# Self-attention of a decoder layer: transposes of four heads side by side in three PSUM banks, copied bank by bank ahead of the next group's exponentials

### What is the reference?

```python
qkv = x @ Wqkv.T
q, k, v = jnp.split(qkv, 3, axis=-1)           # to [b, 16 heads, 256, 8]
q = cos * q + rotate_half(q) * sin
k = cos * k + rotate_half(k) * sin
scores = jnp.einsum('bhqd,bhkd->bhqk', q, k) / math.sqrt(DH)
scores = jnp.where(causal, scores, -jnp.inf)
attn = jax.nn.softmax(scores, axis=-1)
out = jnp.einsum('bhqk,bhkd->bhqd', attn, v)
return out.transpose(0, 2, 1, 3).reshape(b, t, d) @ Wo.T
```

### What does the change do?

The twelve transposes of a group (4 heads x 3 blocks) are laid side by side over banks 4, 5 and 6, four to a bank, and are issued in a function of their own ahead of the scores of group g+1 (or of the next batch's projection). ScalarE copies three whole banks of 512 columns, in place of four times 384, and does so ahead of the exponentials of group g+1. The transposes no longer wait for a copy of their own group.

```diff
-            def sa_outputs(b, g):
+            def sa_turn_group(b, g):
+
                 group = b * SG + g
                 for h in range(GH):
                     pe.wait_ge(sa_exp, GH * group + h + 1)
-                    if h >= 2:
-
-                        pe.wait_ge(sa_pTc, GH * group + h - 1)
                     for c in range(3):
-                        last = turn(psum[:, 4 + h % 2, c * P:(c + 1) * P], s_sa[:, g % 2, h, c * P:(c + 1) * P])
-                    last.then_inc(sa_pT, 1)
-                pe.wait_ge(sa_pTc, GH * group + GH)
+                        i = 3 * h + c
+                        last = turn(psum[:, 4 + i // 4, i % 4 * P:(i % 4 + 1) * P], s_sa[:, g % 2, h, c * P:(c + 1) * P])
+                        if i % 4 == 3:
+                            last.then_inc(sa_pT, 1)
+
+            def sa_outputs(b, g):
+                group = b * SG + g
+                pe.wait_ge(sa_pTc, 3 * (group + 1))
                 if g == 0:
...
             def sa_batch(b, more):
 
                 for g in range(SG):
+                    sa_turn_group(b, g)
                     if g < SG - 1:
                         sa_head_scores(b, g + 1)
...
             def sa_batch(b, more):
                 for g in range(SG):
                     group = b * SG + g
+                    flat_pT = pT_sa.rearrange("p a b -> p (a b)")
+                    for j in range(3):
+                        act.wait_ge(sa_pT, 3 * group + j + 1)
+                        fun(flat_pT[:, j * 4 * P:(j + 1) * 4 * P], psum[:, 4 + j, :], ACT.Copy).then_inc(sa_pTc, 1)
                     if g < SG - 1:
                         sa_exps(b, g + 1)
                     elif not more:
                         value_copy("V0", 0, 1)
                         value_copy("V1", 0, 2)
-                    for h in range(GH):
-                        act.wait_ge(sa_pT, GH * group + h + 1)
-                        fun(pT_sa[:, h, :], psum[:, 4 + h % 2, 0:3 * P], ACT.Copy).then_inc(sa_pTc, 1)
```

### Where does the old version spend its time?

How to read it: one execution, slowest core, us unless ns; L and a number is a source line. 1 busy time by engine, 2 the same in 40 slices (tenths; PEclk the granted TensorE clock), 3 DMA queues, 4 the chain that set the end, 5 groups by cost and what they waited for, 6 DMA issues and landing times. The chain is left out here.

```text
span 3844.0 us, 80864 instructions
## 1 busy us (share of the span) xinstructions
PE 3675.0 (96%) x32204; PEld 3370.0 (88%) x32204; DVE 3261.0 (85%) x5419; ACT 2933.0 (76%) x4723; POOL 976.1 (25%) x1100
## 2 busy tenths in 40 slices
PE   5779999999999999999999999999999999999977
PEld 4669999999989999899999999999999899999954
DVE  7778989889888989888898889898898889885447
ACT  4558888888888888888888878888888888786621
POOL 1222232223222222222222222322222222220000
PEclk7769999999999999999999999999999999999979
DMA  6568877878777787778777878778787777772000
GB/s 154 109 113 161 165 151 148 164 147 159 155 147 154 156 155 154 152 155 156 153 150 156 157 145 165 149 149 163 148 161 157 150 154 150 145 140 45 10 26 19
DMA packets 209190, 533.26 MB, mean 139 GB/s; under 512 B 25392, under 2 KB 62768, under 8 KB 208816
## 3 DMA queue, kind: packets, MB, share of 16 engines
q0 software_dynamic: 151776, 432.06, 62.5%
q1 hardware_dynamic: 57040, 96.04, 7.8%
HBM read 94.96 MB, written 1.05 MB: 25 GB/s over the span
## 5 line engine op out<-in xcount | busy, mean ns | idle before, releaser
L407 POOL DMA_DIRECT2D sums<-relu x1024 | 904.6, 941 | 2427.4 <-DVE relu L923 1755.9
L795 ACT ACTIVATE probT<-banks 128x512 f32<-128x512 f32 (+1 forms) x2048 | 937.9, 513 | 550.8 <-PE banks L448 547.3
L600 PE MATMUL banks<-ctxT,qk_sb 128*128 128x400 f32 (+1 forms) x6144 | 1250.6, 352 | 4.2 <-DVE nmA L1118 3.5
L600 PEld LDWEIGHTS banks<-ctxT,qk_sb 128*128 128x128 f32 x6144 | 1091.1, 189 | 7.5 <-DVE nmA L1118 4.7
L448 PE MATMUL banks<-ident,prob 128*128 128x128 f32 (+1 forms) x6848 | 944.1, 276 | 58.0 <-ACT sums L770 50.0
L918 DVE SCALAR_TENSOR_TENSOR sums<-relu,slope,sums 128x1601 f32<-128x1601 f32 x497 | 935.3, 1882 | 43.8 <-ACT relu L748 43.5
L448 PEld LDWEIGHTS banks<-ident,prob 128*128 128x128 f32 (+1 forms) x6848 | 784.4, 142 | 194.0 <-issue 87.4
L784 ACT ACTIVATE prob<-prob,nm 128x1601 f32<-128x1601 f32 x512 | 838.6, 1638 | 88.2 <-DVE nm L1118 82.6
L1118 DVE CUSTOM_DVE_ANT_0 prob<-banks,sums 128x1200 f32<-128x1200 f32 x512 | 719.2, 1405 | 197.6 <-PE banks L600 108.8
L748 ACT ACTIVATE relu<-dist,neg_knot 128x1601 f32<-128x1601 f32 x512 | 838.0, 1637 | 31.3 <-DVE sums L918 20.8
L635 PE MATMUL banks<-probT,value 128*64 128x128 f32 (+1 forms) x13312 | 784.1, 275 | 24.2 <-DVE xcur L1075 24.2
(11 more groups left out here) (150 smaller groups left out, 2177.8 us busy)
## 6 DMA issues: line engine op xcount, KB each, us to landing
sums<-relu POOLq DMA_DIRECT2D x512, 400.5 KB, 5.7
sums<-relu POOLq DMA_DIRECT2D x512, 400.0 KB, 4.2
dist<-in_fside SPq DMA_DIRECT2D x16, 1601.0 KB, 9.3
wpair<-in_wpair SPq DMA_DIRECT2D x128, 192.0 KB, 3.8
maskb<-in_mask SPq DMA_DIRECT2D x16, 800.5 KB, 7.4
ctxT_in<-in_ctxT SPq DMA_DIRECT2D x16, 800.5 KB, 6.0
wo<-in_wo SPq DMA_DIRECT2D x256, 32.0 KB, 3.2
sums<-maskb POOLq DMA_DIRECT2D x15, 400.5 KB, 4.6
```

The source lines that it names most:

```text
L407: nc.gpsimd.dma_start(sums[:, parity, BY_DMA, lo:hi], buf[:, lo:hi], accum_op=ALU.add).then_inc(added[i], 16)
L600: last = mat(psum[:, 3 * c + i, 0:z - a], qk_sb[:, parity, qp, k % 2, (k // 2) * P:(k // 2 + 1) * P].bitcast(F32R), ctxT[:, s % 2, cp, a:z ...
L795: last = fun(probT[0:m, (u - 1) % 2, ts[0]:ts[-1] + 1, :], psum[0:m, 4 + g % 2, 0:len(ts) * P].rearrange("p (t q) -> p t q", q=P), ACT.Copy)
```

### How long did it take before?

| | |
|---|---|
| time, median of 3 | 3847.93 us (3845.24 to 3848.05) |
| profiled execution: time, span | 3845.82 us, 3844.0 us |
| busy over the whole span: PE, DVE, ACT, POOL | 96%, 85%, 76%, 25% |
| 100 to 150 us: PE, DVE, ACT, POOL busy | 37.91, 36.62, 29.43, 14.72 us of 50 |
| 100 to 150 us: granted TensorE clock, DMA share | 0.72, 0.70 |
| 300 to 350 us: PE, DVE, ACT busy, clock | 49.98, 45.35, 43.59 us of 50, 1.00 |

### What was expected?

With the change confined to self-attention, VectorE, 36.6 us busy of 50, should set the pace. P·V 18 plus scores 9 less projection 7 gives 20 us saved: 3848 - 20 = 3828 us, range 3813 to 3843.

### Faster or slower?

Change in run time: -1.1%.

The changed kernel takes 3805.86 us (median of 4, 3804.58 to 3807.70) against 3846.72 us before, measured beside it: a ratio of 0.9894, 95% interval 0.9877 to 0.9911. The profiled spans are 3804.6 and 3844.0 us, 39.4 us apart.

The account below looks back on a forecast made before the run.

Parts of the forecast that it names:

- the order on ScalarE: Self-attention: copies freeing the transposes' banks stand behind the next group's exponentials; moved ahead, P·V no longer hangs on those.
- 18 of VectorE's 25.6 us of waiting for P·V: Self-attention, VectorE: of 25.6 us waiting for P·V, about 18 us were expected back.
- 9 of its 25.1 us for scores: Self-attention, VectorE: of 25.1 us waiting for scores, about 9 us were expected back.
- 7 for the transposes now ahead of the projection: Next batch's projection, three times: twelve transposes, 3.03 us, ahead of it, VectorE already waiting 2.17 us; 7 us lost.
- the fear: Twelve transposes, 3.03 us at the low clock, stand ahead of every scores and the next batch's projection; projection loses 7 us.
- TensorE's wait of 5.34 us between the transposes of a batch's first group: A batch's first group, the worst case: TensorE stood 5.34 us; this should vanish.
- VectorE sets the pace after the change: Self-attention after the change: VectorE, 36.6 us busy of 50, should set the pace.
- the copies are off the path: ScalarE's copies hardly change, 64 of 483 ns (31 us) to 48 of 592 ns (28 us), and are off the path.
- The other side: Clock stays near 0.72, TensorE bounds, transposes delay VectorE about 1 us in each of 16 groups: 3864 us; slower 0.08.

### Why was the prediction wrong in size?

The cause was as forecast: the order on ScalarE. In the kernel before, ScalarE worked through its list in order (in a batch's first group the copies started 4.8 us after their data was there), and the copies of a group's transposed weights stood behind the exponentials of the next group, so P·V of one group waited for masks and exponentials that it doesn't need, and the following scores waited for P·V. With the copies moved ahead of the exponentials alone, same banks, same order on TensorE, the kernel took 3805.31 us against 3847.42 before; the whole change took 3805.86 against 3846.72. So that one move is the whole gain of 41 us, to the few us that the runs resolve.

**The prediction gave 20 us: 18 of VectorE's 25.6 us of waiting for P·V, 9 of its 25.1 us for scores, less 7 for the transposes now ahead of the projection.** The measured terms are 21.7, 16.3 and, with the other sign, 6.3 us *saved* on the projection; 6.5 us of new waits for the accumulating DMAs, which the prediction left out, go against them. The sum is 37.8 us; with 1.6 us less of VectorE's busy time that is the 39.4 us between the two profiles. Against the forecast of 20 it is 13.3 us more on the projection, 7.3 on scores and 3.7 on P·V, less 6.5 for the DMAs.

**The step that failed first is the projection, minus 7 where it was plus 6.3: a swing of 13.3 us.** The prediction added 3.03 us of transposes to a wait of 2.17 us as if TensorE would still reach that point when it did before. But the same change lets TensorE finish P·V earlier. Before, the projection started at 135.73 us and VectorE, free at 136.4, had to wait:

```profile
135.73 2.78 PE L459 MATMUL banks<-hT 128*128 128x384 f32 x4
```

```profile
138.55 0.42 DVE L976 TENSOR_TENSOR probT<-banks,wf 128x256 f32<-128x256 f32 x1 [2.17 <-PE banks L459]
```

After, transposes (118.01) and projection (119.35 to 120.81) are over before VectorE is free at 122.35:

```profile
118.01 1.51 PE L448 MATMUL banks<-ident,prob 128*128 128x128 f32 x12
119.35 1.46 PE L459 MATMUL banks<-hT 128*128 128x384 f32 x4
```

```profile
122.35 0.41 DVE L981 TENSOR_TENSOR probT<-banks,wf 128x256 f32<-128x256 f32 x1
```

Here TensorE ran at its faster clock, but the lead doesn't hang on that. In the two other batches the same projection took 2.77 and 2.58 us, and still ended 1.8 and 2.1 us before VectorE took it up. The first of the two:

```profile
66.49 2.77 PE L459 MATMUL banks<-hT 128*128 128x384 f32 x4
```

```profile
71.08 0.41 DVE L981 TENSOR_TENSOR probT<-banks,wf 128x256 f32<-128x256 f32 x1
```

So the extra transposes cost nothing at this point, since TensorE now comes to it early enough. With the copies moved ahead alone, and no transposes ahead of it, the projection's waits fell from 6.3 to 0.9 us: the lead comes from the copies. Without that lead the fear was right: with the transposes ahead but the copies left behind the exponentials the kernel was 9 us slower than before, with 12.6 us of waits for the projection.

**The second is the waits for scores, 9 forecast and 16.3 measured,** mis-sized for the same reason: most of the next scores are out while VectorE still works on its bias terms, and the waits fell from 35 to 12. In the second batch, for one, the scores of a group ended at 101.54 us, and VectorE came to the first of them at 102.01 without a wait for scores:

```profile
100.94 0.60 PE L475 MATMUL banks<-probT,value 128*128 128x256 f32 x2
```

```profile
102.01 0.29 DVE L1000 CUSTOM_DVE_ANT_0 prob<-banks,hT 128x128 f32<-128x128 f32 x1
```

**Right: TensorE's wait of 5.34 us between the transposes of a batch's first group is gone,** and P·V there starts ahead of the next group's exponentials. **Right in the main: VectorE sets the pace after the change.** A second copy of its bias-term operation, 35.5 us of work, cost 12 us in the kernel before and 23 us in the changed one, so VectorE still has slack for about a third.

**That the copies are off the path, as the prediction put it, was wrong for the kernel before.** With the three banks and wide copies alone, in the old order, the kernel was 13.5 us faster; there transposes and copies no longer took turns behind the exponentials (1.54 against 2.66 us in a batch's first group). Once the copies go first, the layout adds nothing that these runs can show.

**The other side, the clock staying near 0.72 and TensorE becoming the bound, came by half.** The clock did stay near, 0.73 in the stage after 0.69, but TensorE, busy 166.5 of 203.6 us, did not become the bound, and the time fell all the same. With the copies alone moved the kernel gained as much at 0.71, and one of its batches got 5.95 us shorter while its clock fell from 0.72 to 0.66. Filling TensorE's waits in the kernel before with 216 idle transposes brought the clock to 0.77 but only 12 us, the cost of the filling included. How much of the 41 us comes by way of the slightly higher clock is not separated; these runs speak for a smaller part.

What stays open: whether the three banks, or the early transposes, cost or save anything once the copies come first, since a kernel with copies first, three banks and TensorE's old order was not run. And one such order is left: the copies still stand behind ScalarE's work on the bias, and TensorE's P·V waited for them in the changed kernel, 40 us to the first score addition:

```profile
PE banks L501 <- ACT sums L770: 19.8, 10, 3.4
```

VectorE in turn waited only 3.9 us for P·V there; what moving the copies further ahead would bring was not run.

### What carries over to other kernels?

Look in each engine's order for a copy that frees a consumer but stands behind work of the next round, and move it first: one move of a few lines held the whole 41 us here, and the new layout with the new order on TensorE added nothing that the runs could show. When a change shortens a loop, reread every other wait with the engines' new lead, instead of adding new work to old arrival times. Waits of the engine that will set the pace can be summed one by one: here VectorE's, before less after, gave 37.8 of the 39.4 us.

### What did the runs show of the hardware?

Idle transposes on TensorE made the kernel faster: 216 of them in the waits of the kernel before raised the stage's granted clock from 0.69 to 0.77. From 40 us to the first score addition TensorE ran 185 more matmuls and was busy only 4.2 us longer (190.6 against 186.4 us), and the kernel took 12 us less. By the Trainium skill (TensorE: Matmul & The Clock Gate, section "Part 1: The HAM clock gate (the "warmup" mystery)") it is activity that releases the throttle; the trace agrees, at 0.77 against 0.69.

Both levels of the clock come within one batch. In the changed kernel twelve transposes took 2.80 us at 109.00 us, at a granted clock of 0.50 (1.2 GHz), some 5 us after TensorE had stood idle for 2.32 us. The next twelve took 1.51 us at 118.01 us, at 1.00 (2.4 GHz), TensorE having worked without a gap in between.
